# A three-stage layer kernel: gating and scan in one block, another layout for the scan and its Toeplitz rows, weights made ternary earlier

### What does this kernel compute?

```python
# layer 2, on z = layernorm(x1):
xg = z * sigmoid(z @ Wg.T + bg)
def step(s, xt):                                   # s: (batch, 256 channels, 16 states)
    s = einsum('bdn,dnm->bdm', s, A) + xt[..., None] * Bp
    return s, einsum('bdn,dn->bd', s, Cp) + Dp * xt
y = scan(step, 0, xg over 32 tokens) + xg
x2 = x1 + layernorm(y) * gamma + beta
# layer 3, on x = layernorm(x2), for w_fc (1024 x 256) and w_proj (256 x 1024):
scale = mean(abs(w), axis=1); tern = clip(round(w / scale), -1, 1)
h = x @ (tern_fc * scale_fc).T + gate * (x @ v.T @ fast_b.T @ u.T)
out = x2 + (max(h, 0) ** 2) @ (tern_proj * scale_proj).T
```

### What does the change do?

Stages 1 and 2 become one block. The impulse responses are read back as windows of 480 successive elements, into buffers of stage 1 that are free by then, and ACT and POOL copy them, reversed, into `toeplitz`. Channels are permuted in the gate, so that a quarter holds other channels than before. The scan runs for four pieces of 32 batches, each in four blocks of 16 matmuls, with the inputs as the stationary side; a result's partition is a channel quarter and a batch, and it is stored as tokens without a turn. Making `w_fc` ternary, and the small products with `u` and `v`, move into stage 1's groups 14 to 27; `w_proj` is made ternary after the last group. The store of the fourth piece and the addition for the second chunk move into stage 3. The old scan (lines 1191 to 1280) and `toeplitz_load` go away.

```diff
+    def by_channel(cols):
+        return cols.rearrange("p (c q i) -> p c q i", c=4, q=4)
+    def by_place(cols):
+        return cols.rearrange("p (q c i) -> p c q i", q=4, c=4)
...
+            halves = (ctxn[0][:, :, :, :].rearrange("p b t d -> p (b t d)"),
+                      ctxT[:, :, :, :].rearrange("p b k j -> p (b k j)")[:, 0:HALF * 2 * L])
+            y_first = ctxn[1][:, :, :, :].rearrange("p b t d -> p (b t d)")
+            y_pieces = [y_first.rearrange("p (t c) -> p t c", t=L)] + [
+                scan_x[:, (i - 1) * PB:i * PB, :].rearrange("p b c -> p (b c)").rearrange("p (t c) -> p t c", t=L)
+                for i in range(1, PIECES)]
...
+            FC_FIRST, LOW_GROUP, MAGS, SCALE_GROUP, TERNARY = 4, 15, 14, 18, 19
...
+            def place(q, h):
+                rows = slice(q * L, (q + 1) * L)
+                out = toeplitz[rows, :, q * L:(q + 1) * L].rearrange("p (c i) l -> p c i l", c=4)[:, :, 8 * h:8 * h + 8, :]
+                src = halves[h][rows, :].rearrange("p (c i l) -> p c i l", c=4, i=8)[:, :, :, 0:L]
+                return out, src[:, :, :, ::-1]
...
+            def store_piece(sp, i, first, batches, done):
+                for c in range(NB):
+                    dst = bass.AP(tensor=scan_dram.tensor, offset=(i * PB + first) * L * D + c * CQ,
+                                  ap=[[L * D, batches], [D, L], [1, CQ]])
+                    sp.dma_start(dst, y_pieces[i][c * PB + first:c * PB + first + batches, :, :]).then_inc(done, 16)
...
+                    if FC_FIRST <= g < FC_FIRST + MT:
+                        m = g - FC_FIRST
+                        sp.dma_start(fc_in[:, m, :], w_fc[m * P:(m + 1) * P, :]).then_inc(fc_loaded, 16)
...
+                def windows_load(q, h):
+                    span = 8 * 2 * L - L
+                    rows = halves[h][q * L:(q + 1) * L, :].rearrange("p (c w) -> p c w", c=4)
+                    src = bass.AP(tensor=impulse_dram.tensor, offset=(q * 16 + 8 * h) * 2 * L,
+                                  ap=[[1, L], [CQ * 2 * L, 4], [1, span]])
+                    sp.dma_start(rows[:, :, 0:span], src).then_inc(windows_loaded[h], 16)
...
+                sp.wait_ge(impulse_stored, 16)
+                sp.wait_ge(attended, GROUPS - 1)
+                for q in range(NB):
+                    windows_load(q, 0)
                 scan_load_pair(GROUPS - 2)
-                sp.wait_ge(impulse_ready, 1)
-                for c in range(KD):
-                    sp.dma_start(impulse_dram[c * P:(c + 1) * P, :, :],
-                                 impulse[:, c, :].unsqueeze(1).broadcast_to([P, SHIFTS, 2 * L])).then_inc(impulse_stored, 16)
-                sp.dma_start(fc_in[:, :, :], w_fc.rearrange("(m p) d -> p m d", p=P)).then_inc(fc_loaded, 16)
-                sp.dma_start(proj_in[:, :, :], w_proj.rearrange("(k p) h -> p k h", p=P)).then_inc(proj_loaded, 16)
-                sp.wait_ge(impulse_stored, 16 * KD)
-                sp.wait_ge(zeroed, FIRST)
-                toeplitz_load(0)
-                toeplitz_load(1)
+                sp.wait_ge(scored, GROUPS)
+                for q in range(NB):
+                    windows_load(q, 1)
                 step(GROUPS - 1, 0, ())
                 scan_load_pair(GROUPS)
-                toeplitz_load(2)
-                toeplitz_load(3)
                 step(GROUPS, 0, ())
-                sp.wait_ge(scan_loaded, 16 * NB * (GROUPS // 2 - 1))
                 sp.wait_ge(gated_stored[0], 16 * (GROUPS // 2))
                 scan_load(sp, GROUPS - 2, 1)
+                sp.wait_ge(scan_copied, BLOCKS)
+                store_piece(sp, 0, 0, PB // 2, first_stored[0])
+                store_piece(sp, 0, PB // 2, PB // 2, first_stored[1])
                 step(GROUPS + 1, 0, ())
+                sp.wait_ge(first_stored[0], 16 * NB)
+                sp.dma_start(y_in[:, :, :], scan_dram[0:TOK, :].rearrange("(r p) d -> p r d", p=P)).then_inc(y_loaded[0], 16)
+                sp.wait_ge(gated_stored[1], 16 * (GROUPS // 2))
+                scan_load(sp, GROUPS - 1, 1)
+                sp.wait_ge(first_stored[1], 16 * NB)
+                sp.dma_start(y_second[:, :, :], scan_dram[TOK:2 * TOK, :].rearrange("(r p) d -> p r d", p=P)
+                             ).then_inc(y_loaded[1], 16)
+                for i in range(1, PIECES - 1):
+                    sp.wait_ge(scan_copied, (i + 1) * BLOCKS)
+                    store_piece(sp, i, 0, PB, y_stored[i])
...
+                def scan_block(n):
+                    i, k = divmod(n, BLOCKS)
+                    half = k // 2
+                    pe.wait_ge(low_placed, placed(half))
+                    pe.wait_ge(high_placed, placed(half))
+                    if k == 0:
+                        pe.wait_ge(scan_loaded[i], 16 * NB * (5 if i == PIECES - 1 else 4))
+                    if n == 2:
+                        pe.wait_ge(exp_done, GROUPS)
+                        pe.wait_ge(neg_max_ready, GROUPS)
+                    if n == 3:
+                        pe.wait_ge(side_copied, GROUPS + 1)
+                    if n == 4:
+                        pe.wait_ge(hq_ready, GROUPS)
+                        pe.wait_ge(dot_done, GROUPS)
+                    if n == 5:
+                        pe.wait_ge(hq_lo_ready, GROUPS)
+                        pe.wait_ge(hq_hi_ready, GROUPS)
+                    at_least(pe, scan_copied, n + 1 - len(ring))
+                    for t in range(4):
+                        for c in range(NB):
+                            j = c * 16 + k * 4 + t
+                            mm = pe.matmul(ring[n % len(ring)][c * PB:(c + 1) * PB, t * P:(t + 1) * P],
+                                           scan_x[:, i * PB:(i + 1) * PB, j], toeplitz[:, j, :], start=True, stop=True)
+                    mm.then_inc(scanned, 1)
...
+                for g in range(GROUPS + 1):
+                    step(g, 0, ())
+                for n in range(4):
+                    scan_block(n)
+                turn_z(GROUPS - 1)
+                for n in range(4, 6):
+                    scan_block(n)
+                sum_gate(GROUPS - 1)
+                for n in range(6, 12):
+                    scan_block(n)
+                for turn in range(6):
+                    weight_turn(turn)
+                for n in range(12, 16):
+                    scan_block(n)
+                for turn in range(6, 11):
+                    weight_turn(turn)
...
+                    if g == GROUPS:
+                        place_rows(0, 0)
...
-                        act.activation(z[:, :], resid[:, bass.ds(g - 2, 1), :].rearrange("p a d -> p (a d)"), ACT.Identity,
+                        act.activation(by_place(z[:, :]), by_channel(resid[:, g - 2, :]), ACT.Identity,
...
+                def y_block(n):
+                    i, k = divmod(n, BLOCKS)
+                    act.wait_ge(scanned, n + 1)
+                    if n == 0:
+                        act.wait_ge(attended, GROUPS)
+                    act.copy(y_pieces[i].rearrange("p t (q i) -> p t q i", q=NB)[:, :, :, k * 4:(k + 1) * 4],
+                             ring[n % len(ring)][:, :].rearrange("p (i q t) -> p t q i", i=4, q=NB)
+                             ).then_inc(scan_copied, 1)
...
+                    if g >= GROUPS - 1:
+                        h = g - (GROUPS - 1)
+                        pool.wait_ge(zeroed, FIRST)
+                        pool.wait_ge(hcq_lo_ready, g)
+                        pool.wait_ge(windows_loaded[h], 16 * NB)
+                        for q in range(2, NB):
+                            pool.tensor_copy(*place(q, h)).then_inc(high_placed, 1)
+                            pool.wait_ge(high_placed, 2 * h + q - 1)
...
+                def weights(g):
+                    if MAGS <= g < MAGS + 4:
+                        m = 2 * (g - MAGS)
+                        dve.wait_ge(fc_loaded, 16 * MT)
+                        ins = dve.tensor_reduce(fc_scale[:, m:m + 2], fc_in[:, m:m + 2, :], AX.X, ALU.add,
+                                                apply_absolute_value=True)
+                        if m == MT - 2:
+                            ins.then_inc(sums_done, 1)
+                    if g == SCALE_GROUP:
+                        scales(dve, fc_scale[:, :], D, slice(0, MT), 1)
+                        dve.reciprocal(u_rec[:, :], fc_scale[:, :]).then_inc(u_rec_made, 1)
+                        dve.tensor_tensor(fc_square[:, :], fc_scale[:, :], fc_scale[:, :], ALU.mult)
+                    if TERNARY <= g < TERNARY + MT:
+                        m = g - TERNARY
+                        ternary(dve, fc_in[:, m, :], m, fc_temp, 1, m)
...
+                    if g == GROUPS + 1:
+                        dve.wait_ge(proj_loaded, 16)
+                        dve.tensor_reduce(proj_scale[:, :], proj_in[:, :, :], AX.X, ALU.add, apply_absolute_value=True
+                                          ).then_inc(sums_done, 1)
```

(189 more changed lines are left out.)

1582 lines of the change are left out of this document (733 added, 849 removed).

### Where does the old version spend its time?

One profiled execution on the slowest core, in us unless ns is written; L12 is line 12 of the kernel. 1 busy time (PEld: TensorE's weight loads), 2 busy tenths in 40 slices (PEclk: granted clock), 3 DMA queues, 4 the chain that ended last, 5 costly groups with the idle time before them and its releaser, 6 DMA issues. The chain is left out here.

```text
span 555.9 us, 12923 instructions
## 1 busy us (share of the span) xinstructions
PE 491.9 (88%) x4070; PEld 417.1 (75%) x4070; DVE 415.0 (75%) x1177; ACT 365.4 (66%) x857; POOL 334.9 (60%) x430
## 2 busy tenths in 40 slices
PE   3497799999999999999999850995699999999996
PEld 2276688787878787888788730894488888888885
DVE  1489988888888888888888641982469888987744
ACT  3465587868777777777777520655487688768753
POOL 1387676767676767675767320000388878878653
PEclk9799999999999999999999985899699999999999
DMA  6643356465645655565556755336600222021102
GB/s 216 173 167 129 106 142 206 141 198 158 193 157 178 181 171 167 168 198 156 179 145 200 228 79 54 66 104 144 158 3 12 66 77 77 2 77 38 39 1 76
DMA packets 90051, 69.90 MB, mean 126 GB/s; under 512 B 49520, under 2 KB 73344, under 8 KB 89984
## 3 DMA queue, kind: packets, MB, share of 16 engines
q1 hardware_dynamic: 89984, 69.08, 44.0%
HBM read 55.96 MB, written 13.11 MB: 124 GB/s over the span
## 5 line engine op out<-in xcount | busy, mean ns | idle before, releaser
L1563 POOL TENSOR_TENSOR sq_lo<-scan_x,sq_hi 128x512 fp32r<-128x512 f32 x63 | 83.1, 1319 | 33.7 <-ACT sq_hi L1535 33.7
L478 PE MATMUL turn_ps<-ident,ctxn 128*128 128x128 f32 x512 | 70.3, 282 | 4.3 <-DMA ctxn<-in_ctx 4.3
L478 PEld LDWEIGHTS turn_ps<-ident,ctxn 128*128 128x128 f32 x512 | 58.3, 145 | 17.9 <-issue 13.2
L608 ACT COPY ctxT<-turn_ps 128x512 f32<-128x512 f32 x128 | 68.1, 582 | 5.1 <-PE turn_ps L478 5.1
L1527 ACT ACTIVATE relu<-fc_ps,fc_square 128x512 f32<-128x512 f32 x64 | 43.8, 685 | 31.4 <-PE fc_ps L1461 31.3
L1605 DVE SCALAR_TENSOR_TENSOR scan_x<-fc_ps,relu 128x512 f32<-128x512 f32 x64 | 43.8, 684 | 25.0 <-ACT relu L1527 24.4
L727 POOL TENSOR_TENSOR hc_lo<-hc_probT,hc_hi 128x256 fp32r<-128x256 f32 x32 | 23.4, 733 | 57.5 <-ACT hc_hi L615 57.5
L713 POOL TENSOR_TENSOR rstd<-ve,neg_half 128x1 f32<-128x1 f32 x64 | 35.2, 549 | 31.0 <-DVE ve L860 20.2
L1457 PE MATMUL fc_ps<-toeplitz,fc_T 128*128 128x512 f32 x128 | 52.1, 407 | 0.8 <-DVE scan_x L1605 0.8
L1457 PE MATMUL fc_ps<-xn_lo,fc_T 128*128 128x512 f32 x128 | 51.0, 398 | 0.0
L719 POOL TENSOR_TENSOR proj_in<-proj_in,fc_in 128x512 f32<-128x512 f32 x31 | 49.4, 1593 | 0.0
(11 more groups left out here) (195 smaller groups left out, 1415.9 us busy)
## 6 DMA issues: line engine op xcount, KB each, us to landing
ctxn<-in_ctx SPq DMA_DIRECT2D x32, 1024.0 KB, 5.4
resid<-in_x SPq DMA_DIRECT2D x32, 128.0 KB, 5.0
ctx_end<-in_ctx SPq DMA_DIRECT2D x32, 128.0 KB
gated_tokens<-gated SPq DMA_DIRECT2D x32, 128.0 KB, 5.9
scan_x<-gated_tokens SPq DMA_DIRECT2D x60, 64.0 KB, 4.8
out<-resid SPq DMA_DIRECT2D x7, 512.0 KB, 3.1
scan_tokens<-scan_x SPq DMA_DIRECT2D x4, 768.0 KB, 9.6
y_in<-scan_tokens SPq DMA_DIRECT2D x4, 512.0 KB, 4.3
```

The lines of the kernel that those rows point to most:

```text
L478: mm = pe.transpose(turn_ps[b % 2][:, (c * JT + t) * P:(c * JT + t + 1) * P], ctxn[p][:, b, t, c * P:(c + 1) * P], ident[:, :])
L608: act.copy(ctxT[:, b, :, 0:J - 1], turn_ps[b % 2][:, :].rearrange("p (k j) -> p k j", k=KD)).then_inc(ctxT_copied, 1)
L1563: pool.tensor_tensor(sq_lo[:, m, :], sq[m % SQ], sq_hi[:, m, :].bitcast(F32), ALU.subtract).then_inc(sq_lo_done, 1)
```

### How long did it take before?

| | us |
|---|---|
| time, median of 3 (lowest, highest) | 559.65 (557.54, 561.68) |
| time of the profiled execution | 557.7 |
| its span | 555.9 |
| last matmuls of stage 1 begin | 325.46 |
| stage 2's first matmul | 346.11 |
| its last weight turn is copied, about | 385.4 |
| stage 3's first matmul | 390.60 |

### What did the forecast say?

PE was taken to pace stage 1, and the unoverlapped 64.7 us tail before stage 3 to set the end. The tail's gain of 34 and a DVE charge of 4 gave 559.65 − 34 + 4, about 529 us, range 516 to 544.

### Faster or slower?

The edit saved 3.7% of the run time.

The kernel now takes 539.25 us (median; 536.75 to 539.74), against 559.47 before: a ratio of 0.9627, 95% interval 0.9589 to 0.9666. The range of the prediction, 516 to 544, holds it; its point, 529, is 10 us too low. The profiled execution's span is 536.4 us, 19.5 less than before; the spans of its four executions lie between 534.2 and 537.2, so a difference of two or three us between single spans means little.

What follows compares the result with a forecast made beforehand.

Steps and rivals of the forecast that it cites:

- PE's 20 us of waiting for rows and block start: Tail between stages 1 and 3: of 64.7 us, PE waits 20 for Toeplitz rows and block start, all setting the end.
- the rows would be placed when stage 1's last group ends: End of stage 1: after the change the Toeplitz rows should be placed about when its last group ends.
- the scan and the weights take 24 to 32 us on PE: PE in the tail: four scan pieces at most 24 us, nearer 16 at full clock, plus weight turns about 8.
- the other chain takes 27 us: Tail, beside PE's chain: first piece about 6 us, store and load some 11, then first chunk's norms on DVE; 27 in all.
- the 31 had room for gate and reload: Tail put at 31 us in place of 64.7, with the last group's gate and reload threaded through; a gain of 34.
- the stores would leave the barrier: Block end before stage 3: the barrier's 5 us, PE's wait while last stores are issued, no longer contains the last store.
- DVE's 11 us of new work in the groups: Stage 1 groups: eight ternary pairs of 0.9 us and sums, 11 us, against DVE's 38 idle in 272; much hides.
- a charge of 4 us for stage 1: Stage 1: cost charged for DVE's added work that does not hide, 4 us; nothing charged for stage 3.
- The other side, a stage 1 longer by 1.1 us in each of 32 groups: Stage 1: permuted gate, extra waits and POOL copies add 35 us, giving 565; called unlikely; slower by over 1%: 0.05.

### Why the prediction held in its range and missed by ten microseconds

The main cause of the measured gain is that the stretch between stage 1's last projection and stage 3's first matmul shrank from 64.7 to 31.4 us. The prediction put it at 31. Of the 33.3 us, 20.3 are the pause ahead of the scan, which is gone; 8.5 the stretch from the first scan matmul to the last turned weight, 30.8 us long where it was 39.3 (with the last group's gate now inside it); and 4.5 the end of the block. Three parts were tried one by one: with the Toeplitz rows read in the old 128-byte runs the span grew by 15.4 us; with the scan held until the last group's tokens were read back, by 15.0; with every scan matmul issued twice (14 us of extra work), by 10.6. The three were not tried together, and their sum stands for nothing.

The pause also slowed what came behind it. Before, the first 128 matmul records of the scan took 6.1 us at a mean granted clock of 0.61, after 13 us in which PE stood idle (0.50 from 340 to 346, the lower of its two levels, 1.2 GHz); the first 128 of the changed kernel, behind work, took 3.7 us at 1.00. With the changed kernel's scan held behind a pause of 6.4 us, its first piece took 7.1 us from its start to the issue of its store, at 0.60, in place of 4.4. Two windows of PE's work on the first records, before and after (stretch, length, busy us of the engines with instruction counts, clock, DMA share, GB/s):

```profile
346.10:352.20 6.10, 6.09 (x129) 5.96 (x129) 5.41 (x13) 2.13 (x3) 0.42 (x4) 0.61 0.30 60
339.70:344.10 4.40, 3.74 (x129) 3.48 (x128) 3.31 (x6) 3.23 (x5) 2.81 (x6) 1.00 0.18 49
```

*That PE's 20 us of waiting for rows and block start are on the path to the end, and that the rows would be placed when stage 1's last group ends.* Right in the mechanism: the scan follows the last projection at once. Of the 20 us only 17.7 were waiting; 2.5 were PE's work on the last group's gate, which still has to be done and now lies inside the scan.

*That the scan and the weights take 24 to 32 us on PE.* Right, at its lower end. The four pieces were taken at 16 to 24 us, four times the old first form, and keep PE busy for 16.4; the weights take 8.2 with their copies. That is some 25 in all. PE's chain ended at 31 us, because it also held the last group's gate and 3.2 us of waiting for the last group's tokens, which the prediction named and did not price.

*That the other chain takes 27 us: 6 for the first piece, 11 for its store and load, then the norms.* It took 31: 4.4 for the first piece, 16.0 for store and load, 10.6 for the norms. The norms were right. Store and load (344.11 to 360.07) were under-priced by 5: the first piece leaves in eight DMAs from 16 partitions each, issued over 9.4 us, where the eight old ones took 5.14, and the load of the first chunk was issued at 354.96, behind the last group's store. That the total still came to 31 is partly luck: this chain was added up to 27, the 31 had room for gate and reload on PE's chain, and that room happened to cover the store's miss on this one.

*That the stores would leave the barrier.* Right for the fourth piece's store: PE waits 1.05 us at the block's end, where it waited 5.8. The issuing of the second and third pieces' stores stayed inside and ends at 370.49, 0.16 us ahead of the norms, so this chain too leaves nothing to spare.

*That DVE's 11 us of new work in the groups would mostly hide, at a charge of 4 us for stage 1.* This is the step that failed. Stage 1 ended 13.9 us later, 9.9 more than the charge, and that is nearly the whole miss of 10 us (the sum itself, 559.65 − 34 + 4, is 529.65 and was put at 529). The prediction set 11 us of work against 38 us of idle time in a stretch of 272, an average of 1.3 us a group. In a group there was only one piece of that worth using, some 0.6 us of waiting for POOL's product ahead of the state sum; the rest are gaps of about 0.1 us and less. In the timeline of one group of the kernel before:

```profile
83.49 0.69 DVE L820 TENSOR_REDUCE fc_in<-proj_in 128x32 f32<-128x512 f32 x1 [0.63 <-POOL proj_in L719]
```

The pair of operations also was not the 0.9 us that it takes in stage 2 of the kernel before, but 1.67, beside that product. It filled the wait and cost 0.76 us in each of eight groups, 6.1 in all. With one of the two operations left out (0.98 us) a group took 9.16 us, against 9.12 before and 9.88 with both: that it is the amount of DVE's work in this place which costs the time is shown. Moved to the end of the group, where the pair takes 0.83 us, it cost nearly the same (9.74 us a group); there DVE's wait is open again, so a full DVE does not explain that figure, and its cause stays open.

The rest of the 13.9 us was not in the sum at all. The largest part is 3.8 us in the last group (11.5 us between PE's last two projections, 7.6 before), where ACT and POOL wait for the windows to land, with work behind them that PE needs:

```profile
329.30 1.04 ACT L925 COPY toeplitz<-ctxn 32x1024 f32<-32x1024 f32 x1 [2.01 <-DMA ctxn<-impulse]
329.43 2.13 POOL L1187 COPY toeplitz<-ctxn 32x1024 f32<-32x1024 f32 x2 [3.10 <-DMA ctxn<-impulse]
330.97 1.07 PE L767 MATMUL att_ps<-ctxn,hc_probT 128*32 128x256 f32 x16 [2.10 <-ACT hc_probT L950]
```

With the rows read in the old way, and so without these copies, that group took 7.6 us again. The others are 1.5 in the group with three more DVE operations on the low-rank product; 1.2 in the group whose PE work gained that product; 0.8 where the scales are made; 1.05 before the first group's sum, where POOL gained three copies. With the 6.1 these come to 14.5, and the remaining groups were some 0.5 shorter together. The causes of the four smaller ones are read from the trace and were not tested.

*The other side, a stage 1 longer by 1.1 us in each of 32 groups.* It did not come: groups without new work kept 9.1 us, so the permuted gate itself cost nothing that can be seen; the copies cost time in the first and the last group only.

### What carries over to other kernels?

Idle time of an engine, summed over a steady loop, does not say what can be added to it: look in one turn of the loop for the gaps, what ends each, and what an operation takes beside the neighbour that runs there, then add work in portions that fit a gap. Here one operation of 0.98 us in place of a wait of 0.63 cost 0.04 us a group, and two of 1.67 together cost 0.76. When a serial tail is shortened, list every chain through it to its end: here three came out equal, so that lengthening one of them moved the end; that shortening one alone would gain little follows from it, and was not tried. Many small issues on one DMA queue cost twice, by their own time and by what waits behind them: with the rows read in 16 issues, SP spent 17.5 us on them, and tokens ready at 338.09 were stored at 349.88.

### What did the runs show of the hardware that was not expected?

The same DVE operation on the same shape took about twice as long beside a POOL operation. The comparison of a 128 x 256 tile took 0.842 us (median of 8) beside POOL's state product and 0.344 with the pair moved to the end of the group, where POOL had nothing to run; the operation after it 0.832 and 0.485. In one group of the changed kernel, as POOL's timeline shows, the comparison (234.64 to 235.49) ends 0.14 us after POOL's product, and the second operation (to 236.36) 0.28 us after POOL's next addition:

```profile
233.73 1.62 POOL L1113 TENSOR_TENSOR proj_in<-proj_in,below 128x512 f32<-128x512 f32 x1
235.28 0.80 POOL L1126 TENSOR_TENSOR resid<-resid,proj_scale_all 128x256 f32<-128x256 f32 x1
```

The Trainium skill, page "SBUF — State Buffer", section "Who interferes with whom", says that DVE and GpSimd (POOL) share a pair of ports as an exclusive lock, that a DVE instruction in a two-port mode or with two inputs in SBUF can contend for it, and that whichever issues first has it for its whole instruction while the other blocks. This trace agrees in that both operations are longer beside POOL's and end just behind them; a block through the whole of POOL's product it does not show, as the 0.14 us left behind that product are less than the 0.344 that the comparison takes alone.

Issuing a DMA had a price that differed with its form: the 16 loads of Toeplitz rows in 128-byte runs cost SP about 1.1 us each, the eight loads of windows of 480 elements 0.45.
